# A selective scan on one core: ScalarE makes a-1, GpSimd multiplies it by x, VectorE forms addend and h*C in place in PSUM

## The chip, the core and the metric

One core of a Trainium2 chip runs the whole program. The metric is device time in microseconds, from start to end of one execution; the kernel before takes 1458.59 us (median of 3 runs, 1458.08 to 1458.7).

## What is computed

Two sequences of 2048 tokens with 256 channels go through a layer norm and then, in parallel, through a selective scan with 16 states per channel and a mixture of 8 experts (2 per token). The change concerns the scan alone:

```python
delta = softplus(x @ W_delta.T + delta_bias)
B_sel, C_sel = (x @ W_B.T), (x @ W_C.T)        # each [b, l, 256, 16]
def step(h, (x_t, delta_t, B_t, C_t)):
    A_bar = exp(delta_t[..., None] * A)
    B_bar = (A_bar - 1.0) / A * B_t
    h = A_bar * h + B_bar * x_t[..., None]
    y_t = sum(h * C_t, axis=-1)
```

## The kernel before

The program has four stages: a prologue (layer norm, split of the weights, routing; to 98 us of the span), the scan over the first sequence (row 0), the experts, and the scan over the second sequence (row 1). Both scans are the function `scan_phase`. It cuts a sequence into 4 chunks of 512 tokens, and a chunk into 32 tiles: tile s has one half of the channels (hf, 128 partitions) and one state n (0 to 15), 512 tokens long. So there are 8 chunks and 256 tiles in all. The body of a chunk has its 32 tiles unrolled. It stands in a loop for the first three chunks of a row, where the chunk number c is a register, and once more behind the loop for the fourth, where c is a constant.

For a tile the five engines do the following; each engine works through its own list in order, and semaphores tie the lists together.

- TensorE: `project_b` and `project_c`, 6 matmuls of 512 columns each (L934), fill one of two PSUM banks `Bps` and one of two banks `Cps`. At s = 3 of a chunk `project_z` adds 12 matmuls (L76) for the next chunk's delta, and in row 1 `turn` adds 8 transposes at s = 8 and 22.
- ScalarE: `exp_tile` (L701) makes a = exp(delta A) three tiles ahead, into 4 buffers `aexp`; `save_state` (L691) copies the last column of a scanned tile and so waits for each scan. At s = 6 the softplus for the next chunk (L89 to L96, with two loads of activation tables) stands in its list; in row 0 there are also 8 pieces per chunk of a weight split (L717, L721), in row 1 some scaling of expert outputs (L736, L744).
- VectorE: `u_op` (L861) forms (a-1)*B from SBUF and PSUM into SBUF; `scan_op` (L869) runs h = a*h + ux along the 512 tokens; `hc_op` (L878) forms h*rA*C into the SBUF buffer `hcb` (for n = 0 straight into the sum's bank); `acc_op` (L889) adds it to the sum `Yps`, which lies in PSUM, and for n = 15 writes the total into `yall` in SBUF. Row 1 has four `close_op` (L897) more per chunk.
- GpSimd: `uxb` = `ub` * x (L783), the addend of the scan. Other work stands in its list between these: the low half of the weight split (L804) and scatters (L810) in row 0, gathers (L832) and two additions per group (L819, L825) in row 1, and in both the restored x (L767) and delta (L793, L798).

The order on VectorE is written out by hand, and between a step and the one that needs its result stands another tile's step:

```python
for s in range(1, TILES + 1):
    u_op(c, s)
    scan_op(c, s - 1)
    if s >= 2: acc_op(c, s - 2)
    hc_op(c, s - 1)
```

The order on TensorE is `project_b(s)`, `project_c(s - 1)`; before, the bank of B comes free with `u_op`, that of C with `hc_op`.

Of the kernel before, what the change touches and what calls it, by code (L numbers as in the profile page):

```python
# [513 lines left out]
def scan_phase(nc, io, keep, banks, ctx, row):  # L514
# [10 lines left out]
    def sem(name):  # L525
        return ctx.enter_context(nc.semaphore(f"{name}_{row}"))

    AR = 4
    aexp = sb("aexp", [P, AR, CH], F32)
    ub = sb("ub", [P, 2, CH], F32)  # L530
    uxb = sb("uxb", [P, 2, CH], F32)
    hb = sb("hb", [P, AR, CH], F32)
    hcb = sb("hcb", [P, 2, CH], F32)
    x32 = sb("x32", [P, KC, CH], F32)
    state = sb("state", [P, TILES], F32)
    Bps, Cps, Yps, Ops = banks[0:2], banks[2:4], banks[4:6], banks[6:8]
    xT, WB, WC, A = keep["xT"], keep["WB"], keep["WC"], keep["A"]
    rel, zt, dcur, yall = keep["rel"], keep["zt"], keep["dcur"], keep["yall"]

    a_ready = sem("a_ready")  # L540
    B_ready = sem("B_ready")
    C_ready = sem("C_ready")
    u_done = sem("u_done")
    ux_done = sem("ux_done")
    h_done = sem("h_done")
    hc_done = sem("hc_done")
# [6 lines left out]
    ln_done = sem("ln_done")  # L553
    delta_done = sem("delta_done")

    U_CR, UX_CR, H_CR, HC_CR, ACC_CR, ST_CR, D_CR = 2, 1, AR, 2, 1, AR, 1
    AHEAD = AR - 1
    ACCS = TILES - KC
    Z_AT, Z_LOG, D_NEXT, D_HERE = 3, 6, 20, 2

    if split_weights:
# [119 lines left out]
    @block.scalar  # L681
    def _(act):
        act.sem_inc(state_saved, ST_CR)
        if split_weights:

            act.wait_ge(keep["zeros_out"], 16)
        act.sem_inc(z_taken, KC)

        def save_state(c, s):
            act.wait_ge(h_done, c * TILES + (s + 1 + H_CR))  # L690
            nc.scalar.activation(state[:, s:s + 1], hb[:, s % AR, CH - 1:CH], ACT.Copy).then_inc(state_saved, 1)  # L691

        def exp_tile(c, s):

            hf, n = tile(s % TILES)
            if n == 0:

                act.wait_ge(delta_done, c * 2 + (s // N + 1))

            act.wait_ge(h_done, c * TILES + (s + 1))  # L700
            nc.scalar.activation(aexp[:, s % AR], dcur[:, hf, :], ACT.Exp,  # L701
                                 scale=A[:, hf, n:n + 1]).then_inc(a_ready, 1)

        def body(c, last, final):
            for s in range(TILES):
                if not (final and s + AHEAD >= TILES):
                    exp_tile(c, s + AHEAD)
                save_state(c, s)
                if s == Z_LOG and not last:

                    act.wait_ge(delta_done, c * 2 + 2)
                    softplus_parts(nc, act, keep, Ops, z_ready, c + 1, z_chain, c * (KC + 1), z_taken, ln_done)
                if split_weights and s % STRIDE == 1 and s // STRIDE < PIECES:
                    k = s // STRIDE
                    par = k % 2
                    act.wait_ge(piece_in[par], (c * (PIECES // 2) + (k // 2 + 1)) * 16)
# [12 lines left out]

        def weigh(c, g, q, last):  # L730

            tok = bass.ds(group_chunk(c, g, last) * CT + q, 1)
            if q == 0:
                act.wait_ge(gathered[g], c * (2 * CT * 16) + 2 * CT * 16)
            for k in range(2):
                ins = nc.scalar.activation(gat[:, g, q, k], gat[:, g, q, k], ACT.Copy, scale=keep["w"][:, k, tok])  # L736
            if q == CT - 1:
                ins.then_inc(weighted[g], 1)

        def take_y(c, g, last):  # L740

            act.wait_ge(acc_done, (c + (1 if last and g == 0 else 0)) * ACCS + 1)
            act.wait_ge(turned, group_at(c, g, last) + 1)
            nc.scalar.activation(ycur[:, g], yall[:, bass.ds(group_chunk(c, g, last), 1)].squeeze(1), ACT.Copy,  # L744
                                 scale=1.0 / (WSCALE * WSCALE)).then_inc(ycur_done, 1)

        for s in range(AHEAD):
            exp_tile(0, s)
        chunks(act, body)

    @block.gpsimd
    def _(pool):
        pool.sem_inc(ux_done, UX_CR)
        pool.sem_inc(delta_done, D_CR)
        if split_weights:
            pool.sem_inc(p_lo, 2)
# [6 lines left out]

        def restore_x(c, hf, products):

            pool.wait_ge(ux_done, products + 1)
            nc.gpsimd.tensor_tensor(x32[:, hf], chunk(xT, c)[:, 0, hf], chunk(xT, c)[:, 1, hf],  # L767
                                    ALU.add).then_inc(x32_done[hf], 1)

        def body(c, last, final, scatter=()):  # L770
# [4 lines left out]
                pool.wait_ge(idx_done, c + 1)  # L775
            for s in range(TILES):
                hf, n = tile(s)
                pool.wait_ge(u_done, c * TILES + (s + 1 + U_CR))

                pool.wait_ge(h_done, c * TILES + (s + AR - 1))  # L780
                if n == 0:
                    pool.wait_ge(x32_done[hf], c + 1)
                nc.gpsimd.tensor_tensor(uxb[:, s % 2], ub[:, s % 2], x32[:, hf], ALU.mult).then_inc(ux_done, 1)  # L783
                if s == 5:

                    restore_x(c, 1, c * TILES)
# [59 lines left out]
    @block.vector  # L846
    def _(dve):
        v = nc.vector
        dve.sem_inc(u_done, U_CR)  # L849
        dve.sem_inc(h_done, H_CR)  # L850
        dve.sem_inc(hc_done, HC_CR)
        dve.sem_inc(acc_done, ACC_CR)
        if combine:
            dve.sem_inc(o_ready, 2)
        v.memset(state[:], 0.0)

        def u_op(c, s):

            dve.wait_ge(a_ready, c * TILES + (s + 1))
            dve.wait_ge(B_ready, c * TILES + (s + 1))  # L860
            v.scalar_tensor_tensor(ub[:, s % 2], aexp[:, s % AR], -1.0, Bps[s % 2][:], ALU.add,  # L861
                                   ALU.mult).then_inc(u_done, 1)

        def scan_op(c, s):

            dve.wait_ge(ux_done, c * TILES + (s + 1 + UX_CR))

            dve.wait_ge(state_saved, c * TILES + (s + 1))
            v.tensor_tensor_scan(hb[:, s % AR], aexp[:, s % AR], uxb[:, s % 2], state[:, s:s + 1],  # L869
                                 ALU.mult, ALU.add).then_inc(h_done, 1)  # L870

        def hc_op(c, s):

            hf, n = tile(s)
            dve.wait_ge(C_ready, c * TILES + (s + 1))
            dve.wait_ge(h_done, c * TILES + (s + 1 + H_CR))
            dst = Yps[hf][:] if n == 0 else hcb[:, s % 2]
            v.scalar_tensor_tensor(dst, hb[:, s % AR], keep["rA"][:, hf, n:n + 1], Cps[s % 2][:], ALU.mult,  # L878
                                   ALU.mult).then_inc(hc_done, 1)

        def acc_op(c, s):

            hf, n = tile(s)
            if n == 0:
                return
            dve.wait_ge(hc_done, c * TILES + (s + 1 + HC_CR))
            dve.wait_ge(acc_done, c * ACCS + (hf * (N - 1) + n - 1 + ACC_CR))
            dst = chunk(yall, c)[:, hf] if n == N - 1 else Yps[hf][:]
            v.tensor_tensor(dst, Yps[hf][:], hcb[:, s % 2], ALU.add).then_inc(acc_done, 1)  # L889

        def close_op(c, g, half, last):

# [9 lines left out]
        def body(c, last, final):  # L902

            for s in range(1, TILES + 1):
                if not (final and s == TILES):
                    u_op(c, s)
                scan_op(c, s - 1)
                if s >= 2:
                    acc_op(c, s - 2)
                hc_op(c, s - 1)  # L910
                for g in range(2) if combine else ():
                    if CLOSE_AT[g] <= s < CLOSE_AT[g] + 2 and not (last and g == 0):
                        close_op(c, g, s - CLOSE_AT[g], last)
            acc_op(c, TILES - 1)
            if last:
                for half in range(2):
                    close_op(c, 0, half, last)

        u_op(0, 0)
        chunks(dve, body)  # L920

    @block.tensor
    def _(pe):
# [368 lines left out]
```

## Time and profile before

| | |
|---|---|
| median of 3 runs | 1458.59 us |
| span of the profiled execution | 1459.1 us |
| row 0, first scan to last addition | 103.9 to 561.8 us |
| experts | 561.8 to 998 us |
| row 1, first scan to last addition | 1002.6 to 1451.2 us |
| VectorE busy | 1122.0 us, 77% |
| TensorE matmuls busy | 1220.7 us, 84% |
| GpSimd busy | 870.4 us, 60% |
| ScalarE busy | 593.4 us, 41% |

The shares are averages over stages of different kinds: during the experts TensorE is nearly always busy and VectorE a third of the time, during the scans VectorE is busy for nine tenths or more. A stage is read from its own stretch.

### The profile page before, as it was taken

The numbers are of one execution on the slowest core, as the hardware profiler recorded it, in microseconds if no ns is written. First come the engines' busy times: TensorE is split into PE (matmuls) and PEld (weight loads), VectorE is DVE, ScalarE is ACT, GpSimd is POOL, SyncE is SP. The second block draws the span as 40 slices with busy tenths as digits, with TensorE's granted clock in tenths as the row PEclk, the third lists the DMA queues.
The fourth block names the chain that finished last, engine by engine and source line by source line (L and its number), as shares of the span: only waits on it lengthen the run. The fifth ranks groups of instructions, "written<-read, shape, count | busy, mean of one in ns | idle before, by whom it ended". The sixth has DMA issues, their size and how long they took to land. (4 is left out here: it accounts for less than half of the span.)

```text
span 1459.1 us, 23731 instructions
## 1 busy us (share of the span) xinstructions
PE 1220.7 (84%) x7674; PEld 727.2 (50%) x7674; DVE 1122.0 (77%) x1357; ACT 593.4 (41%) x1128; POOL 870.4 (60%) x582
## 2 busy tenths in 40 slices
PE   1668888878879776999999999999888878888775
PEld 0533333333333324899989999995333333333332
DVE  6869999999999995334334334336999999999998
ACT  3735425425434533444444444443532532532331
POOL 3639979979988983010010010015978978988975
PEclk9569999999999998999999999999999999999998
DMA  6672312321321325777777777762102101101100
GB/s 208 220 243 80 133 70 83 112 93 53 137 97 47 112 101 182 257 244 256 257 243 258 257 243 258 257 200 89 40 15 61 36 18 58 40 18 54 37 11 30
DMA packets 89546, 189.84 MB, mean 130 GB/s; under 512 B 13249, under 2 KB 63937, under 8 KB 79521
## 3 DMA queue, kind: packets, MB, share of 16 engines
q1 hardware_dynamic: 75872, 126.56, 26.2%
q0 software_dynamic: 13632, 62.80, 13.2%
q8 instruction: 18, 0.29, 0.1%
q14 instruction: 24, 0.19, 0.0%
HBM read 139.52 MB, written 49.81 MB: 130 GB/s over the span
## 5 line engine op out<-in xcount | busy, mean ns | idle before, releaser
L783 POOL TENSOR_TENSOR uxb<-ub,x 128x512 f32<-128x512 f32 x256 | 466.9, 1825 | 100.3 <-DVE ub L861 97.1
L934 PE MATMUL bank<-k_xT,k_WC 128*128 (+1 forms) x1536 | 388.2, 390 | 150.8 <-DVE hcb L878 130.3
L869 DVE TENSOR_TENSOR_SCAN hb<-aexp,state,uxb 128x512 f32<-128x512 f32 x256 | 417.0, 1629 | 25.4 <-POOL uxb L783 25.4
L934 PE MATMUL bank<-k_xT,k_WB 128*128 (+1 forms) x1536 | 388.2, 391 | 10.3 <-DVEq L849 10.0
L934 PEld LDWEIGHTS bank<-k_xT,k_WC 128*128 128x128 f16 x1536 | 139.1, 99 | 382.8 <-DVE hcb L878 207.0
L691 ACT ACTIVATE state<-hb 128x1 f32<-128x1 f32 x256 | 51.7, 202 | 553.7 <-DVE hb L869 553.7
L934 PEld LDWEIGHTS bank<-k_xT,k_WB 128*128 128x128 f16 x1536 | 153.9, 101 | 203.7 <-issue 21.4
L1062 POOL DMA_DIRECT2D w<-wsplit x39 | 20.9, 537 | 381.0 <-DVE yo L1192 372.5
L1102 PE MATMUL bank<-xbt,k_xT 128*128 128x256 f16 x1872 | 213.0, 274 | 2.7 <-ACT xbt L1148 2.7
L1117 PE MATMUL bank<-w,hs 128*128 128x256 f16 x1872 | 210.6, 273 | 0.0
L1102 PEld LDWEIGHTS bank<-xbt,k_xT 128*128 128x128 f16 x1872 | 184.2, 98 | 25.4 <-issue 1.8
L1117 PEld LDWEIGHTS bank<-w,hs 128*128 128x128 f16 x1872 | 181.6, 98 | 20.4
L861 DVE SCALAR_TENSOR_TENSOR ub<-aexp,bank 128x512 f32<-128x512 f32 x256 | 173.0, 676 | 13.8 <-PE bank L934 12.1
L1159 ACT ACTIVATE h<-bank,k_yall 128x256 f32<-128x256 f32 x312 | 127.1, 475 | 135.6 <-PE bank L1102 130.0
L701 ACT ACTIVATE aexp<-k_dcur,k_A 128x512 f32<-128x512 f32 x256 | 180.6, 708 | 3.4 <-DVEq L850 2.4
L878 DVE SCALAR_TENSOR_TENSOR hcb<-hb,k_rA,bank 128x512 f32<-128x512 f32 x240 | 176.1, 734 | 0.9
L1183 DVE CAST hs<-h 128x1024 f16<-128x1024 f32 x78 | 54.0, 692 | 143.9 <-ACT h L1159 143.9
L889 DVE TENSOR_TENSOR bank<-bank,hcb 128x512 f32<-128x512 f32 x224 | 149.9, 669 | 0.0
L1192 DVE SCALAR_TENSOR_TENSOR yo<-bank,b 128x512 f32<-128x512 f32 x39 | 27.0, 691 | 114.0 <-PE bank L1117 114.0
L832 POOL DMA_INDIRECT k_xT<-ys,sidx x64 | 92.4, 1444 | 9.8 <-issue 6.0
L1185 DVE TENSOR_TENSOR hs<-h,hs 128x1024 f16<-128x1024 f32 x78 | 95.6, 1225 | 2.7
L810 POOL DMA_INDIRECT xs<-xrows,k_slot x64 | 83.5, 1305 | 10.1 <-issue 9.6
(121 smaller groups left out, 759.3 us busy)
## 6 DMA issues: line engine op xcount, KB each, us to landing
k_xT<-wsplit SPq DMA_DIRECT2D x39, 1024.0 KB, 4.9
w<-wsplit POOLq DMA_DIRECT2D x39, 1024.0 KB, 5.4
k_yall<-in_W SPq DMA_DIRECT2D x32, 512.0 KB, 4.3
wsplit<-k_yall SPq DMA_DIRECT2D x32, 512.0 KB, 3.2
xs<-k_yall SPq DMA_DIRECT2D x1, 9984.0 KB, 32.1
k_yall<-xs SPq DMA_DIRECT2D x39, 256.0 KB, 4.8
ys<-yo SPq DMA_DIRECT2D x39, 256.0 KB, 2.2
b<-in_b POOLq DMA_DIRECT2D x39, 128.0 KB, 5.4
```

What stands on the lines that cost most here:

```text
L701: nc.scalar.activation(aexp[:, s % AR], dcur[:, hf, :], ACT.Exp, scale=A[:, hf, n:n + 1]).then_inc(a_ready, 1)
L783: nc.gpsimd.tensor_tensor(uxb[:, s % 2], ub[:, s % 2], x32[:, hf], ALU.mult).then_inc(ux_done, 1)
L832: nc.gpsimd.indirect_dma_start(out=gat[:, g, q, k, :], out_offset=None, in_=io["ys"], in_offset=bass.IndirectOffsetOnAxis(sidx[:, g, k, q: ...
L861: v.scalar_tensor_tensor(ub[:, s % 2], aexp[:, s % AR], -1.0, Bps[s % 2][:], ALU.add, ALU.mult).then_inc(u_done, 1)
L869: v.tensor_tensor_scan(hb[:, s % AR], aexp[:, s % AR], uxb[:, s % 2], state[:, s:s + 1], ALU.mult, ALU.add).then_inc(h_done, 1)
L878: v.scalar_tensor_tensor(dst, hb[:, s % AR], keep["rA"][:, hf, n:n + 1], Cps[s % 2][:], ALU.mult, ALU.mult).then_inc(hc_done, 1)
L889: v.tensor_tensor(dst, Yps[hf][:], hcb[:, s % 2], ALU.add).then_inc(acc_done, 1)
L934: ins = mm(bank[:], W[:, a, kc, n, hf * P:(hf + 1) * P], chunk(xT, c)[:, b, kc, :], start=(k == 1), stop=(k == 3 * KC))
L1102: ins = mm(Hps[fc // 2][:, fc % 2 * BT:(fc % 2 + 1) * BT], w1[:, par, kc, a, fc * P:(fc + 1) * P], xbt[:, par, c, kc, :], start=(k == 1), ...
L1117: ins = mm(Yps[par][:, s * D:(s + 1) * D], hs[:, par, a, fc, s * P:(s + 1) * P], w2[:, par, fc // (FC // 2), c, fc % (FC // 2), :], start= ...
L1159: nc.scalar.activation(h32[:, fc, :], Hps[fc // 2][:, fc % 2 * BT:(fc % 2 + 1) * BT], ACT.Gelu_apprx_tanh, bias=b1[:, par, fc:fc + 1], sca ...
L1185: v.tensor_tensor(hs[:, par, 1, fs, :], h32[:, fs, :], hs[:, par, 0, fs, :], ALU.subtract).then_inc(hlo_done, 1)
```

## The change

Each tile's work is dealt out anew. ScalarE gets a second operation per tile, `less_one`, which makes `em1` = a-1 two tiles ahead. GpSimd multiplies that by x (`ax`), before B comes in. VectorE multiplies `ax` by B in place in the bank `Bps` (`ux_op`), scans with that bank as the addend, forms h*rA*C in place in `Cps`, and adds it to the sum, which now lies in `yall` in SBUF for the whole chunk; for n = 0 `hc_op` writes `yall` itself. The number of VectorE operations per tile stays at four (three for n = 0). The order on VectorE becomes that of one tile after another, so that each step stands right behind the one whose result it needs. The bank of B is held until the scan is done, that of C until the addition.

```diff
+        def less_one(c, s):
+            act.wait_ge(a_ready, c * TILES + (s + 1))
+            act.wait_ge(ax_done, c * TILES + s)
+            nc.scalar.activation(em1[:, s % 2], aexp[:, s % AR], ACT.Copy, bias=-1.0).then_inc(em1_done, 1)
...
                 if not (final and s + AHEAD >= TILES):
                     exp_tile(c, s + AHEAD)
+                if not (final and s + EM_AHEAD >= TILES):
+                    less_one(c, s + EM_AHEAD)
                 save_state(c, s)
...
-                pool.wait_ge(u_done, c * TILES + (s + 1 + U_CR))
-                pool.wait_ge(h_done, c * TILES + (s + AR - 1))
+                pool.wait_ge(em1_done, c * TILES + (s + 1))
+                pool.wait_ge(ux_done, c * TILES + (s + 1))
...
-                nc.gpsimd.tensor_tensor(uxb[:, s % 2], ub[:, s % 2], x32[:, hf], ALU.mult).then_inc(ux_done, 1)
+                nc.gpsimd.tensor_tensor(ax[:, s % 2], em1[:, s % 2], x32[:, hf], ALU.mult).then_inc(ax_done, 1)
...
-        def u_op(c, s):
-            dve.wait_ge(a_ready, c * TILES + (s + 1))
+        def ux_op(c, s):
+            dve.wait_ge(ax_done, c * TILES + (s + 1 + AX_CR))
             dve.wait_ge(B_ready, c * TILES + (s + 1))
-            v.scalar_tensor_tensor(ub[:, s % 2], aexp[:, s % AR], -1.0, Bps[s % 2][:], ALU.add,
-                                   ALU.mult).then_inc(u_done, 1)
+            v.tensor_tensor(Bps[s % 2][:], ax[:, s % 2], Bps[s % 2][:], ALU.mult).then_inc(ux_done, 1)
...
-            v.tensor_tensor_scan(hb[:, s % AR], aexp[:, s % AR], uxb[:, s % 2], state[:, s:s + 1],
+            v.tensor_tensor_scan(hb[:, s % AR], aexp[:, s % AR], Bps[s % 2][:], state[:, s:s + 1],
                                  ALU.mult, ALU.add).then_inc(h_done, 1)
...
-            dst = Yps[hf][:] if n == 0 else hcb[:, s % 2]
+            dst, done = (chunk(yall, c)[:, hf], acc_done) if n == 0 else (Cps[s % 2][:], hc_done)
...
-            dve.wait_ge(hc_done, c * TILES + (s + 1 + HC_CR))
-            dve.wait_ge(acc_done, c * ACCS + (hf * (N - 1) + n - 1 + ACC_CR))
-            dst = chunk(yall, c)[:, hf] if n == N - 1 else Yps[hf][:]
-            v.tensor_tensor(dst, Yps[hf][:], hcb[:, s % 2], ALU.add).then_inc(acc_done, 1)
+            dve.wait_ge(hc_done, c * (TILES - KC) + (hf * (N - 1) + n))
+            dve.wait_ge(acc_done, c * TILES + (s + ACC_CR))
+            dst = chunk(yall, c)[:, hf]
+            v.tensor_tensor(dst, dst, Cps[s % 2][:], ALU.add).then_inc(acc_done, 1)
...
             for s in range(1, TILES + 1):
-                if not (final and s == TILES):
-                    u_op(c, s)
+                ux_op(c, s - 1)
                 scan_op(c, s - 1)
-                if s >= 2:
-                    acc_op(c, s - 2)
                 hc_op(c, s - 1)
+                acc_op(c, s - 1)
...
-            pe.wait_ge(hc_done, c * TILES + (s + 1))
+            pe.wait_ge(acc_done, c * TILES + (s + 1))
...
-            pe.wait_ge(u_done, c * TILES + (s + 1))
+            pe.wait_ge(h_done, c * TILES + (s - 1 + H_CR))
```

## Rows read from the trace of the kernel before

**Rows 1.** Busy time by stretch: us, then each engine's busy time; first and last chunks.
```profile
103.90:220.20 116.30, 96.99 (x413) 39.53 (x410) 110.40 (x127) 49.16 (x88) 102.74 (x61) 0.96 0.26 91
...
449.40:561.80 112.40, 86.44 (x367) 34.76 (x366) 107.89 (x125) 46.45 (x84) 97.72 (x57) 0.97 0.29 99
1002.60:1114.10 111.50, 95.47 (x423) 41.38 (x421) 107.83 (x130) 41.77 (x90) 94.93 (x59) 0.97 0.14 42
...
1339.40:1451.20 111.80, 85.39 (x363) 34.52 (x362) 107.31 (x127) 30.98 (x77) 92.52 (x52) 0.94 0.08 24
```

**Rows 2.** Timeline, row 1, two tiles: start us, duration us, engine, line.
```profile
1202.04 1.27 DVE L869 TENSOR_TENSOR_SCAN hb<-aexp,state,uxb 128x512 f32<-128x512 f32 x1
1202.19 2.19 POOL L783 TENSOR_TENSOR uxb<-ub,x 128x512 f32<-128x512 f32 x1 [0.85 <-DVE ub L861]
...
1204.33 2.36 POOL L825 TENSOR_TENSOR ob<-ob,xres 128x1024 f32<-128x1024 f32 x1
...
1205.06 2.71 DVE L869 TENSOR_TENSOR_SCAN hb<-aexp,state,uxb 128x512 f32<-128x512 f32 x1
```

**Rows 3.** Groups by line, whole span: count, busy us, mean ns, idle before.
```profile
L869 DVE TENSOR_TENSOR_SCAN hb<-aexp,state,uxb 128x512 f32<-128x512 f32 x256 | 417.0, 1629 | 25.4 <-POOL uxb L783 25.4
...
L717 ACT ACTIVATE k_yall<-k_yall 128x1024 f32<-128x1024 f32 x32 | 33.4, 1043 | 0.0
...
L286 ACT ACTIVATE stWd<-stWd 128x512 f32<-128x512 f32 x1 | 0.6, 630 | 15.4 <-DMA k_dbias<-in_dbias 15.4
...
L365 DVE TENSOR_TENSOR k_Wd<-stWd,k_Wd 128x512 f16<-128x512 f32 x1 | 0.6, 628 | 0.0
```

**Rows 4.** Lines by themselves: count, ns min/median/max, first and last start.
```profile
L889 DVE TENSOR_TENSOR bank<-bank,hcb x224: 661/668/676, 111.4 to 1449.2; 128x512 f32<-128x512 f32 x112
...
L783 POOL TENSOR_TENSOR uxb<-ub,x x256: 1254/1880/2200, 101.9 to 1445.7; 128x512 f32<-128x512 f32 x128
...
L934 PEldq FUSED_REGOPS  x24: 46/46/65, 98.1 to 1220.3; - x24
```

**Rows 5.** Timeline, VectorE, end of a looped chunk and start of the next.
```profile
218.99 0.69 DVE L889 TENSOR_TENSOR k_yall<-bank,hcb 128x512 f32 x1 [0.23 <-DVE hcb L878]
219.62 0.69 DVE L861 SCALAR_TENSOR_TENSOR ub<-aexp,bank 128x512 f32<-128x512 f32 x1
220.22 1.28 DVE L869 TENSOR_TENSOR_SCAN hb<-aexp,state,uxb 128x512 f32<-128x512 f32 x1
221.54 0.75 DVE L878 SCALAR_TENSOR_TENSOR bank<-hb,k_rA,bank 128x512 f32<-128x512 f32 x1
```

**Rows 6.** Timeline, VectorE, the unrolled last chunk of row 1.
```profile
1402.48 1.27 DVE L869 TENSOR_TENSOR_SCAN hb<-aexp,state,uxb 128x512 f32<-128x512 f32 x1
...
1403.86 0.75 DVE L878 SCALAR_TENSOR_TENSOR hcb<-hb,k_rA,bank 128x512 f32<-128x512 f32 x1
...
1449.75 0.73 DVE L878 SCALAR_TENSOR_TENSOR hcb<-hb,k_rA,bank 128x512 f32<-128x512 f32 x1
1450.51 0.69 DVE L889 TENSOR_TENSOR k_yall<-bank,hcb 128x512 f32<-128x512 f32 x1
```

**Rows 7.** Timeline, ScalarE, the softplus at s = 6 of a chunk.
```profile
241.31 0.20 ACT L691 ACTIVATE state<-hb 128x1 f32<-128x1 f32 x1 [3.66 <-DVE hb L869]
241.47 0.69 ACT L89 ACTIVATE k_zt<-bank,k_dbias 128x512 f32<-128x512 f32 x1
...
248.52 0.72 ACT L701 ACTIVATE aexp<-k_dcur,k_A 128x512 f32<-128x512 f32 x1
```

**Rows 8.** Timeline, TensorE, the 12 matmuls of project_z and the next projection.
```profile
223.65 2.75 PE L76 MATMUL bank<-k_xT,k_Wd 128*128 x12
...
226.24 1.46 PE L934 MATMUL bank<-k_xT,k_WB 128*128 x6
```

**Rows 9.** Timeline, start of row 1: the first exponentials and the first scan.
```profile
999.66 2.56 ACT L701 ACTIVATE aexp<-k_dcur,k_A 128x512 f32<-128x512 f32 x4
...
1002.58 1.28 DVE L869 TENSOR_TENSOR_SCAN hb<-aexp,state,uxb 128x512 f32<-128x512 f32 x1 [0.70 <-POOL uxb L783]
```

More of the change, by code:

```diff
@@ L529, in scan_phase @@
     aexp = sb("aexp", [P, AR, CH], F32)
-    ub = sb("ub", [P, 2, CH], F32)
-    uxb = sb("uxb", [P, 2, CH], F32)
+    em1 = sb("em1", [P, 2, CH], F32)
+    ax = sb("ax", [P, 2, CH], F32)
     hb = sb("hb", [P, AR, CH], F32)
-    hcb = sb("hcb", [P, 2, CH], F32)
     x32 = sb("x32", [P, KC, CH], F32)
     state = sb("state", [P, TILES], F32)
-    Bps, Cps, Yps, Ops = banks[0:2], banks[2:4], banks[4:6], banks[6:8]
+    Bps, Cps, Ops = banks[0:2], banks[2:4], banks[6:8]
     xT, WB, WC, A = keep["xT"], keep["WB"], keep["WC"], keep["A"]
@@ L542, in scan_phase @@
     C_ready = sem("C_ready")
-    u_done = sem("u_done")
+    em1_done = sem("em1_done")
+    ax_done = sem("ax_done")
     ux_done = sem("ux_done")
@@ L554, in scan_phase @@
     delta_done = sem("delta_done")
-    U_CR, UX_CR, H_CR, HC_CR, ACC_CR, ST_CR, D_CR = 2, 1, AR, 2, 1, AR, 1
+    AX_CR, UX_CR, H_CR, HC_CR, ACC_CR, ST_CR, D_CR = 1, 2, AR, 0, 2, AR, 1
     AHEAD = AR - 1
-    ACCS = TILES - KC
+    EM_AHEAD = AHEAD - 1
     Z_AT, Z_LOG, D_NEXT, D_HERE = 3, 6, 20, 2
@@ L740, in take_y @@
         def take_y(c, g, last):
-            act.wait_ge(acc_done, (c + (1 if last and g == 0 else 0)) * ACCS + 1)
+            act.wait_ge(acc_done, (c + (1 if last and g == 0 else 0)) * TILES + ACC_CR)
             act.wait_ge(turned, group_at(c, g, last) + 1)
@@ L748, in _ @@
             exp_tile(0, s)
+        for s in range(EM_AHEAD):
+            less_one(0, s)
         chunks(act, body)
@@ L752, in _ @@
     def _(pool):
-        pool.sem_inc(ux_done, UX_CR)
+        pool.sem_inc(ax_done, AX_CR)
         pool.sem_inc(delta_done, D_CR)
@@ L764, in restore_x @@
         def restore_x(c, hf, products):
-            pool.wait_ge(ux_done, products + 1)
+            pool.wait_ge(ax_done, products + AX_CR)
             nc.gpsimd.tensor_tensor(x32[:, hf], chunk(xT, c)[:, 0, hf], chunk(xT, c)[:, 1, hf],
@@ L848, in _ @@
         v = nc.vector
-        dve.sem_inc(u_done, U_CR)
+        dve.sem_inc(ux_done, UX_CR)
         dve.sem_inc(h_done, H_CR)
-        dve.sem_inc(hc_done, HC_CR)
         dve.sem_inc(acc_done, ACC_CR)
@@ L876, in hc_op @@
             dve.wait_ge(h_done, c * TILES + (s + 1 + H_CR))
-            dst = Yps[hf][:] if n == 0 else hcb[:, s % 2]
+            dst, done = (chunk(yall, c)[:, hf], acc_done) if n == 0 else (Cps[s % 2][:], hc_done)
             v.scalar_tensor_tensor(dst, hb[:, s % AR], keep["rA"][:, hf, n:n + 1], Cps[s % 2][:], ALU.mult,
-                                   ALU.mult).then_inc(hc_done, 1)
+                                   ALU.mult).then_inc(done, 1)
         def acc_op(c, s):
@@ L913, in body @@
                         close_op(c, g, s - CLOSE_AT[g], last)
-            acc_op(c, TILES - 1)
             if last:
@@ L917, in body @@
                     close_op(c, 0, half, last)
-        u_op(0, 0)
         chunks(dve, body)
```

## The prediction

> **What bounds the kernel now.** I read the busy times of each chunk first, since the two scan rows hold 906.5 of the 1459.1 us (457.9 from 103.9 to 561.8, 448.6 from 1002.6 to 1451.2) and the change touches nothing else. VectorE is busy for 95% or more of every chunk, 110.4 of 116.3 us in the first, 107.3 of 111.8 in the last [rows 1], of which the first and the last of four chunks in each row are shown. GpSimd comes next with 102.7 of 116.3, and part of that turns out to be waiting; so a chunk lasts as long as VectorE's list.
>
> The timeline then shows what fills that list. From one scan to the next an undisturbed tile takes 3.02 us (1202.04 to 1205.06), and the operations overlap: a step starts before the record of the one ahead ends. But not all tiles are undisturbed. The multiplication on GpSimd that starts 0.15 us after a scan takes 2.19 us, where the fastest of its kind takes 1.25 [rows 2, 4]; and the scan that finds GpSimd in an addition (1204.33 to 1206.69) takes 2.71 instead of 1.27. The two shut each other out. VectorE's addition, with one operand in PSUM and one in SBUF, takes 661 to 676 ns in all 224 cases, whatever GpSimd does [rows 4]. All scans together are busy for 417.0 us [rows 3]; 256 at 1.27 would be 325. So **92 us** of VectorE's list are time behind GpSimd. That is what the change can win.
>
> **The change, part by part.** *The port.* Of VectorE's steps only the scan of before has two tensors in SBUF (a and ux). Afterwards its addend is in PSUM, and every step has one tensor in SBUF, as the addition has now. No row shows a scan of that kind. I take the additions as nearest and let the 92 us go to zero; at the other end they all stay. [...]
>
> *The scan's own length* with PSUM as a source: a 512-wide product with a PSUM operand takes 0.67 [rows 4], a subtraction within SBUF 0.63 [rows 3]. So 0 to +0.04; I take 0, since a 1.27 us scan does not look limited by how it reads. 256 times 0.04 is 10 us, kept for the range.
>
> *The order.* Here is the price. Before, another tile's step stands between a step and its result's user; now `ux_op`, scan, `hc_op`, `acc_op` of one tile stand in a row, each waiting for the last. What such a wait costs is seen where before has one. Scan to `hc_op` around n = 0, where no addition lies between: scan ends 221.50, next starts 221.54 [rows 5]: 0.04. In the unrolled chunk, 1403.75 to 1403.86: 0.11 [rows 6], as one more wait is handled there. `hc_op` to `acc_op`: 1450.48 to 1450.51, 0.03 in the unrolled chunk, but 0.23 at the end of a looped chunk, where the address of y is computed from c behind the wait [rows 5, 6]. I take 0.035 for the three waits of a looped tile, and reckon that the address is computed once per half chunk and kept: TensorE's matmuls also address their input by c, and there are only 24 such computations for 3072 matmuls, 4 in each of 6 looped chunks [rows 4].
>
> A looped tile then is: product 0.67 + 0.035, scan 1.28 + 0.035, h*C 0.75 + 0.035, and the addition 0.61 until the next tile's product starts (a step that started alone is followed after 0.60 to 0.63 [rows 5]): **3.42 us**, against 3.02. In an unrolled chunk 0.07 more: 3.49. A tile with n = 0 has no addition: about 2.8. A looped chunk: 30 x 3.42 + 2 x 2.8 = 108.2; an unrolled one 110.3. Row 1 adds four closing additions of 0.6 per chunk, as before (2.4; two of the last chunk's stand behind its end).
>
> *ScalarE.* `less_one` is one more operation of 0.63 (the 512-wide copy in [rows 3]) per tile, 20 us per chunk, on an engine that is busy 49 of 116 us [rows 1]. It is hidden except where the softplus stands: `less_one` runs two tiles ahead, and the softplus with its table loads holds ScalarE from the save of tile 6 (241.31) to the end of the next exponential (249.24), 7.9 us [rows 7]. Then `less_one`(9) 0.6 and GpSimd's product 1.25 with two handovers of 0.05: 9.9 us after that save. VectorE would want it after 1.4 + 2 x 3.42 = 8.2. **1.7 us** late, once in each of the seven chunks with a softplus.
>
> *GpSimd.* Its product keeps its length, 1.25 when alone, and runs up to two tiles ahead instead of standing between `u_op` and scan. So the other work in its list (up to 2.36 us in one piece [rows 2]) is hidden behind some 6 us of lead; if that lead were gone, each piece would cost what it does now.
>
> *TensorE.* `project_b`(s) now waits for scan s-2 and `project_c`(s) for addition s-2. A projection is 1.30 us in the stream (half of 223.65 to 226.24 [rows 8]). In a plain tile B starts with the end of a scan, C is done 2.8 us later, and is wanted 3.46 after it: hidden. At s = 3 `project_z` puts 2.59 between: from the end of scan 1, B(3), C(2), Z, B(4), C(3) end after 0.05 + 1.30 + 1.30 + 2.59 + 1.30 + 1.46 = 8.0, while `hc_op`(3) is due after 2 x 3.42 + 0.04 = 6.9. **1.1 us** late, seven times.
>
> *Starts.* The third exponential of row 1 ends 1.9 us after the first began, then `less_one` 0.6, product 1.3, `ux_op` 0.7: first scan at about 1004.2 instead of 1002.58 [rows 9], +1.6. Row 0 also starts slowly before (its first chunk is the longest [rows 1]), so I take 0 there.
>
> *Sum.* Row 0: 3 x (108.2 + 2.8) + 110.3 + 2.8 - 0.6 (from scan to addition at its end) = 445.5 against 457.9: -12.4. Row 1: 3 x (108.2 + 2.8 + 2.4) + 110.3 + 1.2 - 0.6 + 1.6 = 452.7 against 448.6: +4.1. Together -8.3. The profiled span, 1459.1, lies 0.5 above the median, so I take the difference from the median: **1450 us**.
>
> **The rivals.** *The stalls are hidden.* If ScalarE's and TensorE's lateness is caught by the buffers, 7 x 2.8 = 20 us go: 1431. For it: the lead of two tiles; against it: the sums above exceed that lead.
>
> *Slower: the address of y behind the wait.* If the register with y's address is not kept, each looped addition pays 0.23 as at 218.99 instead of 0.035: 180 x 0.195 = 35, so 1485; with half of that, 1468. It decides from 8.3/180 = 0.046 us per tile on. For it: the only looped addition in y right behind its `hc_op` paid it; against it: the 24 computations on TensorE.
>
> *Slower: ScalarE is late at its other pieces too.* In row 0 eight weight pieces per chunk, each two operations of 1.04 us (the first of them is L717 [rows 3]), stand between exponentials. If each delays a tile by 0.5 us, 32 x 0.5 = 16: 1466. Against it: my sums give such a piece 3 us of slack.
>
> *The port is not freed*: the change would not do what it says, and the 92 us come on top: 1542. Against it only the analogy with the additions.
>
> *Waits on the own engine cost nothing.* Then a tile stays at 3.02 and 180 x 0.40 + 60 x 0.47 = 100 us go: 1350. The trace speaks against it: 0.03 to 0.11 behind the end of the record with a wait, and a start 0.09 ahead of it without (219.62 + 0.69 against 220.22). [...]
>
> **How the numbers follow.** The forecast, with its own range 1441 to 1460 (stalls a third less, 0.04 more per scan), has 0.56; stalls hidden 0.11; address behind the wait 0.14; ScalarE late 0.11; port not freed 0.06; free waits 0.02. About 0.2% (2.9 us) is what a measurement of this kernel can tell from no change. Of the forecast's share I count 0.42 below 1455.7, 0.10 within 2.9 us of 1458.6 and 0.04 above. Faster: 0.42 + 0.11 + 0.02 = 0.55; same: 0.10 + 0.03 from the two milder slower cases = 0.13; slower: 0.04 + 0.28 = 0.32. The range leaves out the free waits, the kept port, and the far end of the address case: 1428 to 1480.
>
> **What would show it.** In the profile after: all scans within 1.27 to 1.32 and GpSimd's products at 1.25 to 1.30, against a mean of 1.63 and a median of 1.88 [rows 3, 4]; starts of VectorE's steps 0.03 to 0.04 behind the end of the step ahead; a tile of 3.42 from scan to scan; VectorE idle for GpSimd at tile 9 and for TensorE at tile 3. Scans of 2.5 us would overturn it, as would 0.14 or more ahead of each addition in looped chunks, or row 0 not gaining more than row 1.

## The result, and the profile after

The changed kernel takes **1470.62 us** (median, 1469.88 to 1471.29) against 1458.43 us of the kernel before run beside it: a ratio of 1.008, 95% interval 1.0065 to 1.0094, so some 12 us slower where the forecast was 8.3 us faster; the time lies inside its range, on the other side of the kernel before. The profiled execution spans 1469.7 us.

Stretches from the first scan of a chunk to that of the next, first and last chunk of each row, columns as in [rows 1]:

```profile
102.40:219.90 117.50, 92.42 (x404) 37.14 (x402) 105.28 (x127) 65.54 (x120) 80.68 (x63) 0.99 0.27 93
454.10:566.00 111.90, 88.73 (x382) 35.36 (x380) 103.37 (x125) 61.24 (x113) 72.21 (x55) 0.98 0.28 97
1007.40:1121.40 114.00, 91.29 (x409) 38.03 (x410) 107.62 (x131) 58.35 (x122) 73.15 (x61) 1.00 0.13 39
1350.50:1462.00 111.50, 85.70 (x378) 34.44 (x376) 105.83 (x128) 46.19 (x107) 63.23 (x50) 1.00 0.08 23
```

The third busy time is VectorE's. It has less to do than before, 105.3 us in the first chunk against 110.4 [rows 1], yet the chunk lasts longer: it stands still for 12.2 us there, where it stood for 5.9. The page's groups by line show the saving where it was looked for:

```profile
L793 POOL TENSOR_TENSOR ax<-em,x 128x512 f32<-128x512 f32 x256 | 324.1, 1267 | 291.9 <-DVE bank L870 163.9
...
L877 DVE TENSOR_TENSOR_SCAN hb<-aexp,state,bank 128x512 f32<-128x512 f32 x256 | 327.7, 1280 | 9.0
...
L886 DVE SCALAR_TENSOR_TENSOR bank<-hb,k_rA,bank 128x512 f32<-128x512 f32 x240 | 181.1, 755 | 29.8 <-PE bank L938 16.9
L870 DVE TENSOR_TENSOR bank<-ax,bank 128x512 f32<-128x512 f32 x256 | 176.5, 689 | 28.9 <-POOL ax L793 18.8
```

The 256 scans are busy for 327.7 us in place of 417.0 [rows 3], 1.28 us each; GpSimd's product has a median of 1.26 us, where it was 1.88 [rows 4]. One undisturbed tile on VectorE, from the timeline (start, duration):

```profile
229.82 0.75 DVE L886 SCALAR_TENSOR_TENSOR bank<-hb,k_rA,bank 128x512 f32<-128x512 f32 x1
230.61 0.69 DVE L897 TENSOR_TENSOR k_yall<-k_yall,bank 128x512 f32 x1
231.21 0.69 DVE L870 TENSOR_TENSOR bank<-ax,bank 128x512 f32<-128x512 f32 x1
231.94 1.28 DVE L877 TENSOR_TENSOR_SCAN hb<-aexp,state,bank 128x512 f32<-128x512 f32 x1
```

From 228.50 (the scan ahead) to 231.94 it is 3.44 us, against 3.02 [rows 2]; each step starts 0.03 to 0.04 behind the end of the one it needs. So far all is as forecast. What was not forecast stands where VectorE's loop jumps back, shown here at the end of the first chunk, and then in TensorE's columns (first busy time, and the granted clock as the third figure from the end):

```profile
213.36 0.69 DVE L897 TENSOR_TENSOR k_yall<-k_yall,bank 128x512 f32 x1
219.25 0.69 DVE L870 TENSOR_TENSOR bank<-ax,bank 128x512 f32<-128x512 f32 x1 [5.20 <-issue]
219.97 1.28 DVE L877 TENSOR_TENSOR_SCAN hb<-aexp,state,bank 128x512 f32<-128x512 f32 x1
...
226.38 0.76 DVE L886 SCALAR_TENSOR_TENSOR bank<-hb,k_rA,bank 128x512 f32<-128x512 f32 x1 [2.32 <-PE bank L938]
```
```profile
210.00:213.50 3.50, 2.75 (x13) 1.17 (x12) 3.40 (x5) 1.17 (x3) 2.31 (x3) 1.00 0.10 37
...
217.00:220.00 3.00, 0.00 (x0) 0.00 (x0) 0.72 (x2) 0.00 (x0) 0.00 (x0) 0.82 0.02 5
220.00:222.00 2.00, 0.69 (x2) 0.28 (x3) 1.86 (x2) 0.71 (x2) 1.90 (x2) 0.50 0.00 0
222.00:224.00 2.00, 2.00 (x6) 0.76 (x5) 1.97 (x3) 0.63 (x2) 1.69 (x2) 0.50 0.00 0
...
226.00:228.00 2.00, 2.00 (x11) 0.87 (x9) 1.58 (x3) 1.48 (x3) 0.00 (x0) 1.00 0.12 41
```

VectorE waits 5.20 us for nothing that the profile names ("issue"); at the same place the kernel before goes on at once, its next step starting ahead of the end of the last one's record [rows 5]. TensorE, ScalarE and GpSimd run dry meanwhile. TensorE, idle for that time, comes back at 0.50 of its clock, so C for the second tile is late and VectorE waits another 2.32 us. This happens at both back branches of row 0 (8.72 and 8.44 us from scan to scan, then 5.72 and 5.61) and at neither of row 1. In the nine microseconds around the first one, the DMA view has this:

```profile
q14 instruction: 3, 0.02, 1.1%
```

These are three packets of queue q14, which carries instructions; the kernel before has one in as long a stretch around its branch (217 to 226). Over the whole span, the change first and then the kernel before, in packets and MB (8 KB each):

```profile
q14 instruction: 36, 0.29, 0.1%
```
```profile
q14 instruction: 24, 0.19, 0.0%
```

Three smaller stalls stand in the second chunk's timeline:

```profile
234.15 0.76 DVE L886 SCALAR_TENSOR_TENSOR bank<-hb,k_rA,bank 128x512 f32<-128x512 f32 x1 [0.94 <-PE bank L938]
...
254.30 0.70 DVE L870 TENSOR_TENSOR bank<-ax,bank 128x512 f32<-128x512 f32 x1 [1.49 <-POOL ax L793]
...
260.95 0.76 DVE L886 SCALAR_TENSOR_TENSOR bank<-hb,k_rA,bank 128x512 f32<-128x512 f32 x1 [1.20 <-PE bank L938]
```

They are `project_z` at tile 3 and the softplus at tile 9, both in the forecast, and a third at tile 10, in four of the eight chunks, that is not.

### The profile page after: what moved, and what is told of

It reads as the page before. It is cut to its first block and busy times, and to the rows that moved or that the text cites. A ratio compares the mean times of both kernels' runs of the same rounds, so it can differ in the third digit from the quotient of the medians.

```text
span 1469.7 us, 24433 instructions
## 1 busy us (share of the span) xinstructions
PE 1212.1 (82%) x7674; PEld 717.6 (49%) x7674; DVE 1098.5 (75%) x1357; ACT 725.2 (49%) x1384; POOL 673.2 (46%) x582
## 5 line engine op out<-in xcount | busy, mean ns | idle before, releaser
L793 POOL TENSOR_TENSOR ax<-em,x 128x512 f32<-128x512 f32 x256 | 324.1, 1267 | 291.9 <-DVE bank L870 163.9
L938 PE MATMUL bank<-k_xT,k_WC 128*128 (+1 forms) x1536 | 377.0, 382 | 0.0
L938 PEld LDWEIGHTS bank<-k_xT,k_WB 128*128 128x128 f16 x1536 | 133.6, 99 | 432.5 <-DVE hb L877 285.8
L877 DVE TENSOR_TENSOR_SCAN hb<-aexp,state,bank 128x512 f32<-128x512 f32 x256 | 327.7, 1280 | 9.0
L938 PEld LDWEIGHTS bank<-k_xT,k_WC 128*128 128x128 f16 x1536 | 151.8, 99 | 186.3 <-issue 8.9
L886 DVE SCALAR_TENSOR_TENSOR bank<-hb,k_rA,bank 128x512 f32<-128x512 f32 x240 | 181.1, 755 | 29.8 <-PE bank L938 16.9
L870 DVE TENSOR_TENSOR bank<-ax,bank 128x512 f32<-128x512 f32 x256 | 176.5, 689 | 28.9 <-POOL ax L793 18.8
L897 DVE TENSOR_TENSOR k_yall<-k_yall,bank 128x512 f32 (+1 forms) x240 | 164.7, 686 | 8.3
L708 ACT ACTIVATE em<-aexp 128x512 f32<-128x512 f32 x256 | 156.8, 613 | 0.5 <-POOL ax L793 0.5
```

What stands on the lines that cost most here:

```text
L708: nc.scalar.activation(em1[:, s % 2], aexp[:, s % AR], ACT.Copy, bias=-1.0).then_inc(em1_done, 1)
L793: nc.gpsimd.tensor_tensor(ax[:, s % 2], em1[:, s % 2], x32[:, hf], ALU.mult).then_inc(ax_done, 1)
L870: v.tensor_tensor(Bps[s % 2][:], ax[:, s % 2], Bps[s % 2][:], ALU.mult).then_inc(ux_done, 1)
L877: v.tensor_tensor_scan(hb[:, s % AR], aexp[:, s % AR], Bps[s % 2][:], state[:, s:s + 1], ALU.mult, ALU.add).then_inc(h_done, 1)
L897: v.tensor_tensor(dst, dst, Cps[s % 2][:], ALU.add).then_inc(acc_done, 1)
L938: ins = mm(bank[:], W[:, a, kc, n, hf * P:(hf + 1) * P], chunk(xT, c)[:, b, kc, :], start=(k == 1), stop=(k == 3 * KC))
```

## The experiments

Inserted lines shift the line numbers by a few: VectorE's product, scan, h*C and addition are L870, L877, L886, L897 of the changed kernel, and in the copies L874, L881, L890, L901, or near. Theory A supposes that VectorE, at its back branch, has to fetch the start of the loop again, because of where the loop lies in its instruction stream; the expectations call pieces of that stream pages. No run shows how long such a piece is or how many of them are held, and which loops would stall was the author's estimate from counted instructions. Counted in the built programs, the body of VectorE's loop is 259 instructions before and 289 after the change (266 and 296 in row 1); the 30 more are semaphore waits. And row 0's loop begins three instructions earlier, since one initial increment falls away and the first `u_op`, which stood ahead of the loop. Rival B is that the stall comes with the longer body, or from another engine, wherever the loop lies.

### Moving the loop in the instruction stream

Four kernels are the changed one with increments of an unused semaphore ahead of the loop, and nothing else changed (`split_weights` is true in row 0 alone):

```diff
+        if split_weights:
+            for _ in range(50):
+                dve.sem_inc(pad_done, 1)
```

with 50, 33 and 3 of them ahead of row 0's loop, and 45 at the start of VectorE's program.

> [...] Theory A, the back branch of VectorE's loop finds its first page gone and waits for the fetch: both stalls of row 0 (scan to scan 8.72 and 8.44 us where 3.43 is usual) go, and with them the late hc of tile 1 behind a half-clock TensorE (2.2 us each): about 15 us less, 1455 to 1456 us, VectorE's instruction queue with fewer packets, and the spacing of the two scans around each back branch 3.4 to 3.6 us. Theory B, the branch stalls for the body's greater length or for another engine, whatever its place: 1470 to 1471 us with both stalls left.

> The same with 33 increments. [...] Theory A (fetch by place): row 0's two stalls go, and row 1's two back branches, which show none in the changed kernel, get one of about 5 us each, with what follows from it: 1460 to 1471 us, chunk periods of row 0 near 112.5, and of row 1 near 119 after a branch. Theory B (length or another engine): row 0 keeps its stalls and row 1 none, 1470 to 1471 us; theory C (the increments themselves change something at the start of row 0): row 0 and row 1 both without stalls, 1455 us, as with 50.

> [...] If the fetch is all that stood between the forecast and the result: 1455 to 1458 us, 0.1 to 0.3% under the kernel before, and row 1's three full chunks 114 to 115.5 us. [...] If the 50 increments did something else than move the loop, both stalls of row 0 are back: 1470.

> The changed kernel with 45 increments of an unused semaphore at the very start of VectorE's program, where it waits some 5 us for the first rows of x (one increment takes 0.093 us, so 4.2 us in all, behind that wait). [...] If the fetch at VectorE's back branches is all that stood between the forecast and the result: no scan-to-scan spacing over 3.6 us at any back branch of either row, and 1454 to 1458 us, 0.2 to 0.5% under the kernel before run beside it. If something else grew with the change: 1459 to 1463.

Measured, with the two scan-to-scan times over the back branches of each row, the packets of q14, and the ratio to the kernel before run beside each:

| increments | row 0 | row 1 | q14 | time, us | ratio (95%) |
|---|---|---|---|---|---|
| none (the change) | 8.72, 8.44 | 3.43, 3.43 | 36 | 1470.62 | 1.0080 (1.0065 to 1.0094) |
| 3 | 3.47, 3.43 | 6.51, 6.62 | 36 | 1468.89 | 1.0062 (1.0047 to 1.0077) |
| 33 | 3.47, 3.43 | 6.18, 6.02 | 36 | 1466.25 | 1.0054 (1.0036 to 1.0071) |
| 45, at the start | 3.47, 3.43 | 3.44, 3.43 | 26 | 1458.68 | 0.9998 (0.9989 to 1.0007) |
| 50 | 3.47, 3.43 | 3.45, 3.43 | 26 | 1461.15 | 1.0009 (0.9999 to 1.0018) |

Three increments cure row 0 and make row 1 stall; 33 do the same; 45 and 50 leave neither. Here is the kernel with 3 at the same branch of row 0, and then at the first of row 1:

```profile
213.00 0.69 DVE L901 TENSOR_TENSOR k_yall<-k_yall,bank 128x512 f32 x1
213.64 0.70 DVE L874 TENSOR_TENSOR bank<-ax,bank 128x512 f32<-128x512 f32 x1
...
1104.64 0.69 DVE L901 TENSOR_TENSOR k_yall<-k_yall,bank 128x512 f32 x1
1108.31 0.70 DVE L874 TENSOR_TENSOR bank<-ax,bank 128x512 f32<-128x512 f32 x1 [2.99 <-issue]
```

The increments run once, in the prologue or ahead of row 0; what they change at a branch 900 us later can only be where its loop lies. Nor is it when the row begins: with 45 the first scan starts at 102.38, and in the change, which stalls, at 102.45. Rival B falls. A branch costs 3.1 to 3.2 us in row 1 with 3 increments and 2.6 to 2.8 with 33, less than row 0's 5.0 to 5.3, and the "about 5" expected for 33 was too much; why the two rows differ is open. The copy with 3 was put at 1455 to 1458 if no stall was left, and took 1468.89 with row 1's two.

My figures for 50 were missed, 1461 in place of 1455 to 1456, for two reasons. The increments took time themselves (0.093 us from one to the next in the trace's semaphore events; the first scan starts at 104.21 in place of 102.45). And TensorE's clock fell at the start of row 1, so that `hc_op` of its second tile came 2.5 us late; the changed kernel has 1.00 at that place, and this one has

```profile
994.00:998.00 4.00, 1.84 (x5) 0.74 (x6) 3.65 (x5) 1.97 (x4) 3.69 (x4) 0.64 0.21 70
998.00:1002.00 4.00, 4.00 (x11) 1.36 (x9) 1.36 (x2) 1.34 (x3) 3.82 (x4) 0.51 0.12 37
```

So 45 at the program's start is the clean copy. By the ratios its gain over the change is 0.8%, some 12 us; by the two traces 13.8. Its median was forecast at 1454 to 1458 and came out above that, at the time of the kernel before: the stall is the largest part of the miss, not all of it.

The last of this kind has nothing of the change. It is the **kernel before**, with three of VectorE's initial increments in row 0 made by SyncE, so that VectorE's loop begins three instructions earlier:

```diff
-        dve.sem_inc(h_done, H_CR)
-        dve.sem_inc(hc_done, HC_CR)
-        dve.sem_inc(acc_done, ACC_CR)
...
         if split_weights:
+            sp.sem_inc(h_done, H_CR)
+            sp.sem_inc(hc_done, HC_CR)
+            sp.sem_inc(acc_done, ACC_CR)
```

> [...] If touching a fourth page is what costs: both of row 0's back branches stall 2.5 to 5.5 us, with up to 2 us behind each at TensorE's lower clock, and the time is 5 to 15 us above the kernel before (1464 to 1476). If the stall needs the longer body of the changed kernel (or a fourth page used further than a few instructions): the time of the kernel before.

It took 1472.86 us, a ratio of 1.0093 (1.0079 to 1.0107). Its first back branch, to be read beside [rows 5]:

```profile
217.98 0.69 DVE L892 TENSOR_TENSOR k_yall<-bank,hcb 128x512 f32 x1 [0.23 <-DVE hcb L881]
224.69 0.69 DVE L864 SCALAR_TENSOR_TENSOR ub<-aexp,bank 128x512 f32<-128x512 f32 x1 [6.02 <-issue]
225.30 1.28 DVE L872 TENSOR_TENSOR_SCAN hb<-aexp,state,uxb 128x512 f32<-128x512 f32 x1
```

Scan to scan it is 10.06 and 10.07 us over the two branches, in place of 3.97 and 3.95; row 1 is as it was. The kernel before was three instructions away from the same loss; the 30 more in the body aren't needed for it.

The runs show the stall (5.20 us of "issue" at the first branch of the change, 6.02 here), the packets of 8 KB on q14 that come with it (3 around that branch, 4 in the nine microseconds around this one, 217 to 226, and 1 in the kernel before), and that three instructions bring it on or take it away. How much of the stream is held, and in what pieces, they do not show; the expectation's fourth page was an estimate.

### The port: the addend in SBUF again

```diff
-            v.tensor_tensor(Bps[s % 2][:], ax[:, s % 2], Bps[s % 2][:], ALU.mult).then_inc(ux_done, 1)
+            v.tensor_tensor(uxs[:, s % 2], ax[:, s % 2], Bps[s % 2][:], ALU.mult).then_inc(ux_done, 1)
```

and the scan reads `uxs[:, s % 2]` in place of `Bps[s % 2][:]`.

> The changed kernel with the scan's addend written to a buffer of SBUF instead of back into its bank of PSUM; same instructions, same order, same waits, same place of the loop. Port theory (the scan shuts GpSimd out, and waits for it, when both of its inputs lie in SBUF): scans are long again, mean 1.5 to 1.65 us instead of 1.28, GpSimd's product 1.6 to 1.85 instead of 1.27, 60 to 90 us more, 1530 to 1560 us. Rival (the scans became short because GpSimd has one operation less, not because of where the addend lies): scans stay at 1.28 and the time at 1470 us, give or take 5.

It took 1561.14 us, 90.5 above the change and just over the 1560 expected at most. GpSimd's products, its scans, and one tile of the timeline:

```profile
L794 POOL TENSOR_TENSOR ax<-em,x 128x512 f32<-128x512 f32 x256 | 478.9, 1871 | 208.0 <-ACT em L709 112.9
L878 DVE TENSOR_TENSOR_SCAN hb<-aexp,state,uxs 128x512 f32<-128x512 f32 x256 | 413.9, 1617 | 9.1
```
```profile
278.34 5.93 DVE L878 TENSOR_TENSOR_SCAN hb<-aexp,state,uxs 128x512 f32<-128x512 f32 x1
278.63 1.27 POOL L794 TENSOR_TENSOR ax<-em,x 128x512 f32<-128x512 f32 x1
279.85 2.12 POOL L815 TENSOR_TENSOR k_yall<-k_yall 128x1024 f16<-128x1024 f32 x1
281.92 1.26 POOL L794 TENSOR_TENSOR ax<-em,x 128x512 f32<-128x512 f32 x1
```

With both inputs in SBUF this scan lasts 5.93 us while three operations of GpSimd run in a row, and GpSimd's products are long again, with a mean of 1.87 us. The scans lose 86.2 us (413.9 less 327.7). So it is the place of the addend that decides whether scan and product hold each other up; that is what the prediction calls the port. The rival put down for this run, a GpSimd list with one operation less, had no ground: GpSimd makes 256 products before and after.

### The waits between neighbours

First the 50 increments with VectorE's addition deferred by one tile:

```diff
             for s in range(1, TILES + 1):
                 ux_op(c, s - 1)
                 scan_op(c, s - 1)
+                if s >= 2:
+                    acc_op(c, s - 2)
                 hc_op(c, s - 1)
-                acc_op(c, s - 1)
...
+            acc_op(c, TILES - 1)
```

> The changed kernel with the 50 increments (so without the fetch stall by theory A), and VectorE's order in the looped body turned: addend of s-1, scan of s-1, sum of y for s-2, h*C of s-1; the last sum of a chunk behind its loop. The sum then reads an h*C that ended two operations before, and the next addend does not follow on it. What it prices is the wait of a step on the step straight ahead of it on VectorE, some 0.12 us between the end of one and the start of the next against a start ahead of the end. Theory D (those waits set the tile's 3.43 us): two or three of the four go, tile 3.1 to 3.25 us, 128 tiles x 2 rows less the stalls at other engines, 30 to 60 us below the first kernel of this call: 1395 to 1425 us. Theory E (the waits cost nothing, VectorE's operations follow on each other at the same spacing anyway): tile 3.43 and the time of the first kernel, 1455 us, give or take 3.

It took 1399.5 us, a ratio of 0.9588 (0.9571 to 0.9604), 62 us less than with 50 increments alone; a tile is 3.16 us:

```profile
228.41 1.28 DVE L881 TENSOR_TENSOR_SCAN hb<-aexp,state,bank 128x512 f32<-128x512 f32 x1
229.61 0.66 DVE L901 TENSOR_TENSOR k_yall<-k_yall,bank 128x512 f32 x1
230.19 0.75 DVE L890 SCALAR_TENSOR_TENSOR bank<-hb,k_rA,bank 128x512 f32<-128x512 f32 x1
230.85 0.69 DVE L874 TENSOR_TENSOR bank<-ax,bank 128x512 f32<-128x512 f32 x1
231.57 1.28 DVE L881 TENSOR_TENSOR_SCAN hb<-aexp,state,bank 128x512 f32<-128x512 f32 x1
```

The addition now starts 0.08 ahead of the end of the scan's record, and h*C 0.08 ahead of the addition's. Two waits fewer, 0.27 us: 0.13 each. One is left, from the product (230.85 + 0.69 = 231.54) to its scan (231.57).

Next, the order of before with the new dealing of the work: the addend of tile s stands ahead of the scan of s - 1, and B is projected two tiles ahead into four banks.

```diff
-                ux_op(c, s - 1)
+                if not (final and s == TILES):
+                    ux_op(c, s)
                 scan_op(c, s - 1)
+                if s >= 2:
+                    acc_op(c, s - 2)
                 hc_op(c, s - 1)
-                acc_op(c, s - 1)
...
+            acc_op(c, TILES - 1)
...
```

> The new dealing of the work in the order of the kernel before: VectorE's addend of tile s, scan of s-1, sum of y of s-2, h*C of s-1, so that no step follows straight on the one that it needs; B's projection two tiles ahead in four banks of PSUM (two of them are left free by the change). Its loops lie where no fetch stall is expected. If waits between neighbours are what the changed kernel pays (0.12 us each): tile 3.02 to 3.06 us in place of 3.43, near the 3.02 of the kernel before outside its long scans. The stall behind softplus grows, since the addend of a tile is asked for a tile earlier: ScalarE's exponential, a-1 and GpSimd's product of tile 9 end some 10.3 us behind the scan of tile 6, asked for at 4.5: 5 to 6 us a chunk in place of 1.6. Sum: 32 x 3.04 + 6 + 1.5 (TensorE) + 1 = 105.5 us a chunk, 1385 to 1400 us. If the stall doesn't grow: 1365 to 1375.

A tile is 3.02 us, so the last wait's 0.13 is gone too, and the stall behind softplus grew to 5.7 (8.72 from scan to scan). But the time is **1411.14 us** (0.9661), over my 1385 to 1400 and slower than the simpler order: some seven tiles in each chunk of row 0 take 3.5 to 4.1, most of them every third one, where a weight piece stands in ScalarE's list, since GpSimd's product is now asked for a tile earlier. In row 0 VectorE waits for it 34 times, 47.7 us in all, softplus included.

### The stalls

The next copies lengthen that lead: four buffers for `ax` in place of two, with a-1 made a tile earlier; then softplus in two parts, behind tiles 6 and 8. With both, row 1's two back branches stalled, 8.16 and 7.88 us from scan to scan; the third copy has 30 increments at the start of VectorE's program in place of 3 ahead of row 0's loop.

```diff
-    ax = sb("ax", [P, 2, CH], F32)
+    ax = sb("ax", [P, 4, CH], F32)
...
-    EM_AHEAD = AHEAD - 1
+    EM_AHEAD = AHEAD
```
```diff
+                if s == Z_LOG + 2 and not last:
+                    softplus_log(nc, act, keep, z_chain, c * (KC + 1), ln_done)
```

> The kernel in the order of before, with four buffers for the product of x and a-1 in place of two, and a-1 made a tile earlier. If the stall behind softplus is one of ScalarE's distance ahead: one tile more takes 3 us off each of seven, 20 us below the kernel with two buffers, 1365 to 1380 us. If GpSimd or TensorE is what is late there: no difference.

> The same with softplus in two parts, the reads of the bank and the exponential behind tile 6, the logarithm with its two table loads behind tile 8, so that ScalarE is away 3.4 and 3.6 us in place of 7.7 in one go. If ScalarE's absence is the whole stall: none is left at tile 8 to 10, nor the fall of TensorE's clock that follows it, a chunk of 98 to 100 us and 1335 to 1355 us. If TensorE's own delay (project_z) or its clock sets it: a stall of 1.5 us or more stays, 1355 to 1375 us.

> [...] By the fetch theory those two stalls go (4.4 and 4.1 us) and the late hc behind them (1.9 and 0.8): 11 us less, 1350 to 1354 us. If they come from the length of the body (327 instructions) at any place: 1363 us.

They took 1380.09, 1363.21 and **1352.74 us** (0.9445, 0.9332 and 0.9269, the last with 0.9254 to 0.9283). The lead was worth 31 us, more than the 20 of softplus alone, as the weight pieces went with it, and that with some 9 us of new stalls at row 1's branches against it; the time stood at the upper end of its 1365 to 1380. The second missed its 1335 to 1355. In the first two, which have 3 increments ahead of row 0's loop, row 1's loop, where I had expected no stall, stalled at both branches (8.2 and 8.4 us from scan to scan in the first, 8.16 and 7.88 in the second, against 3.77); 30 increments at the program's start in place of the 3 took those away, as forecast. The last is 7.3% under the kernel before, with tiles of 3.02 to 3.03 us, here from scan to scan:

```profile
335.66 1.27 DVE L888 TENSOR_TENSOR_SCAN hb<-aexp,state,bank 128x512 f32<-128x512 f32 x1
336.85 0.66 DVE L908 TENSOR_TENSOR k_yall<-k_yall,bank 128x512 f32 x1
337.43 0.75 DVE L897 SCALAR_TENSOR_TENSOR bank<-hb,k_rA,bank 128x512 f32<-128x512 f32 x1
338.09 0.69 DVE L881 TENSOR_TENSOR bank<-ax,bank 128x512 f32<-128x512 f32 x1
338.69 1.27 DVE L888 TENSOR_TENSOR_SCAN hb<-aexp,state,bank 128x512 f32<-128x512 f32 x1
```

Last, softplus in two parts in the clean copy of the change (45 increments), for the stall at tile 10. The wait for tile 9's product, counted above at tile 9, is called the stall at tile 8 in the expectation, after the scan ahead of it.

> The changed kernel with 45 increments at the start of VectorE's program (no stall at any back branch) and softplus in two parts, behind tiles 6 and 8, so that ScalarE is away 3.4 and 3.6 us instead of 7.7 in one go. What it asks: whether the stall at tile 10 (1.16 us, in some chunks), for which the forecast's sum had no term, comes from the stall at tile 8, in which TensorE stands still and then runs at a lower clock. If so, both go: 7 x 1.6 and some 4 x 1.2 us, 15 us below the same kernel with softplus in one piece, 1441 to 1446 us. If tile 10 is late for ScalarE's or GpSimd's list of its own: tile 8 goes, tile 10 stays or grows, 1446 to 1453 us.

It took 1443.46 us (0.9888; 0.9872 to 0.9905), 15 us less, with 3.43 to 3.50 us from scan to scan there in every chunk. How the first stall brings on the second is seen in TensorE's clock, here of the clean copy's second chunk from the wait for tile 9's product on, and then of the copy with softplus in two:

```profile
246.00:248.00 2.00, 0.85 (x4) 0.20 (x2) 0.93 (x2) 1.97 (x3) 1.85 (x2) 1.00 0.00 0
248.00:250.00 2.00, 0.90 (x4) 0.39 (x5) 1.93 (x3) 2.00 (x5) 1.17 (x2) 0.90 0.18 66
250.00:252.00 2.00, 2.00 (x6) 0.68 (x5) 1.97 (x3) 1.36 (x4) 1.80 (x3) 0.50 0.00 0
```
```profile
246.00:250.00 4.00, 2.92 (x13) 1.20 (x14) 3.86 (x6) 3.97 (x7) 1.42 (x2) 1.00 0.09 33
250.00:254.00 4.00, 3.33 (x16) 1.35 (x15) 3.90 (x5) 3.97 (x8) 3.84 (x4) 1.00 0.14 57
```

While VectorE waits for GpSimd, TensorE has half its work (0.85 and 0.90 of 2 us), and then runs at 0.50; C of tile 10 is 1.20 us late. Without the first stall the clock stays at 1.00 here, and neither stall is left in any chunk. Why some chunks have the fall and others not is open.

## Why the prediction was right and wrong

**Port, and the scan's own length**: right. 92 us were expected of it; the scans gave 89 (417.0 less 327.7), at 1.28 each, 0.01 over the 1.27 of before. The copy with the addend in SBUF shows the cause.

**The order**: right for a tile. 3.42 was expected, 3.43 to 3.44 came in looped chunks and 3.50 in unrolled ones (3.49 expected), 2.81 at n = 0. The addition starts 0.04 us behind the end of h*C, not the 0.23 that the address of y would have cost, so that rival fell. The rival of free waits fell as well: each wait on the step straight ahead costs 0.13 us.

**The step that failed** is in the same part. It counted VectorE's list as operations and the waits between them, and put the loop's jump back at nothing, without giving a reason; [rows 5] show nothing there. What falls away ahead of the loop was priced at nothing, and the added waits for what they take when they run; neither for where they put the loop in the instruction stream. With its loop three instructions earlier, row 0 stalls at both of its jumps back. In the sum this is a missing term of **+14 us**: 5.25 and 5.01 at the two branches, and 4.3 for what TensorE's lower clock (0.50) does behind them. None of the rivals had it. Whether it strikes hung on three instructions, and the profile of before has no row that would have told it.

**ScalarE** and **TensorE**: 1.7 and 1.1 us a chunk were expected; 1.58 (1.30 in row 0's last chunk) and 0.9 to 1.2 came, at the tiles named. "Stalls hidden" fell, and so did ScalarE late at the weight pieces, which cost the changed order nothing. But each stall was taken to end with itself. The one behind softplus lets TensorE's clock fall to 0.50, which costs 1.2 us more in some chunks: a second missing term, the smaller one.

**Starts**: +1.6 was expected in row 1 and came: from its first exponential to its first scan it is 2.92 us before [rows 9] and 4.66 in the clean copy. But the sum doesn't show it, since VectorE's first operation of the experts comes 9.2 us behind row 0's last addition in place of 11.0; from that addition to row 1's first scan it is 440.9 us before and 440.7 in the clean copy. The sum had no such term, and no row shows why. Row 0's first scan came 1.5 us earlier, where 0 was taken.

The clean copy, compared by its rows, shows how the rest adds up. Row 0 is 450.0 us from first scan to last addition, where the sum had 445.5: twice 1.2 for tile 10, 0.7 for the first tile, and some 0.6 in each looped chunk for tiles 0.01 longer and the ones behind n = 0 (3.53). Row 1 is 454.9, where it had 451.1 without the start: 1.3 for the second tile at TensorE's lower clock (0.71 from 992 to 996, 0.86 from 996 to 1000), 0.7 for tile 10, and the same 0.6 a chunk. With row 1's start made up for and row 0's earlier, -8.3 + 4.5 + 3.8 - 1.6 - 1.5 = -3.1 us against the profiled execution of before; the spans give -3.2 (1455.9 against 1459.1). The medians give -0.6 (1458.68 against 1459.24), which they can't tell from nothing. The two differ because a span is 1.6 us under the time of its own execution in the runs that list both: the profiled execution of before took an estimated 1460.7 us, 1.5 above that median, and the clean copy's 1457.49, 1.2 below its own. The prediction's "0.5 above the median" sets a span against a time; like with like it is an estimated 2.1 above the 1458.59, which leaves the forecast as it is, since that starts from the median.

So the mechanism of the gain was there, and the waits of the new order paid for almost all of it, as the sum had it, and a little more: without the stalls at the branches the change can't be told from the kernel before. The 14 us behind the jump back made it slower.

## What to carry to other kernels

Count the instructions of a looped body and of what stands ahead of it, semaphore waits included: here three on VectorE, fewer in the kernel before and more in the change, brought on or took away a stall of 5.0 to 6.1 us at row 0's jumps back, and a few put where the engine waits anyway tell this in one run. Shorter scans (89 us less) and dependent steps put back to back (a tile of 3.44 us in place of 3.02) came close to cancelling out; the same dealing of the work with one other tile's step between producer and user was worth 7%, once the work ahead of it had lead enough, softplus was in two parts and the loops lay clear. And a stall on one engine can cost more than its own length: behind the change's stall of 5.20 us TensorE came back at 0.50 of its clock, and VectorE waited another 2.32.

## What was not expected of the hardware

- A back branch that stalls costs VectorE 5.0 to 6.1 us in row 0 and 2.6 to 3.2 us in row 1 (4.1 to 4.6 with the longest body, 327 instructions), and TensorE's clock falls to 0.50 behind both of the change's (220 to 224 and 340 to 344).
- The instruction packets of q14, VectorE's queue by the runs that change its list alone, are 8 KB each (36 in 0.29 MB). In the change and its copies with increments alone there are 26 where no branch stalls and 36 where two do.
- Increments of a semaphore in a row stand 0.093 us apart on VectorE (the 50 ahead of row 0's loop).
- A scan with two inputs in SBUF lasted 5.93 us while three operations of GpSimd ran in a row; with its addend in PSUM none of 256 took more than 1.282.
